# A two-layer RWKV kernel on one core: rank matmuls over 128 rows, the stack of rank rows by way of DRAM, and a new order of work

## The chip, the cores and the metric

The kernel runs on one core of a Trainium2 chip. The time is that of one execution on the device in microseconds (us), the median of the runs; all data are float32, and the matmuls marked fp32r or f32 below are single passes over such data. A core has TensorE (PE in the rows; PEld is its weight load), VectorE (DVE), ScalarE (ACT), GpSimd (POOL) and SyncE (SP), which here does nothing but issue DMAs. Each engine runs its own list of instructions in order and waits on semaphores that other engines raise.

## The reference

Two RWKV layers, one after the other, over x of 64 sequences x 64 tokens x 256 channels, with 32 heads of 8 channels and a state per sequence. Both layers compute the same up to the names of their weights:

```python
xa = ln(x, ln1);  sx = shifted(xa, state) - xa
xxx = tanh((xa + sx * maa_x) @ maa_w1).reshape(b, l, 5, 32)          # rank 32 for each of 5 inputs
xxx = einsum('blfd,fde->blfe', xxx, maa_w2)                          # the rank matmuls
xk, xw, xv, xr, xg = xa + sx * (maa + xxx)                           # for each of the five
w = exp(-exp(time_decay + tanh(xw @ td_w1) @ td_w2))
r, k, v = xr @ Wr.T, xk @ Wk.T, xv @ Wv.T;  g = silu(xg @ Wg.T)
for each token:  a = k (outer) v;  out = r . (u * a + s);  s = a + w * s     # per head, 8 x 8
og = group_norm(out) * gn_w + gn_b                                   # over the 8 channels of a head
x1 = x + (og * g) @ Wo.T
xc = ln(x1, ln2);  sx2 = shifted(xc, state) - xc
x = x1 + sigmoid((xc + sx2 * ffn_r) @ Wfr.T) * (square(relu((xc + sx2 * ffn_k) @ Wfk.T)) @ Wfv.T)
```

## The kernel before

The work is cut into 16 items: 2 layers x 8 tiles, and a tile is 8 sequences x 64 tokens = 512 tokens (TOK). An item has three stages. Stage A (steps a_...) is the layer norm, the token shift, the rank mixing, the four projections and the decay. Stage B (b_...) is the recurrence in 16 steps: an outer product and a scan on VectorE, a product on GpSimd, and reductions on TensorE after every fourth step; v is kept in DRAM (keep_v, L336) and read back widened, once per step, into four slots (widen_v, L342). Stage C (c_...) is the group norm (center, variance, three Newton rounds for the inverse root, a spread over channels), the output projection with residual, the second layer norm and the feed-forward part with its key, gate and value matmuls, the output and the store.

Each engine has a plan: rows of a tick, a step and its arguments (plan_sp L488, plan_pe L743, plan_act L986, plan_pool L1095, plan_dve L1260). An item's step is due at 1440 x item + tick, and run_slots (L261) and run_flat (L275) put the steps out in that order. Ticks reach from 0 to about 5800, so four items are in flight, and in a period of the steady state every engine does each of its steps once, for different items. The order is all that the ticks decide; when a step starts is decided by the semaphores it waits on and by what stands ahead of it on its engine. SyncE's ticks run ahead of the others' by about 1300. The openings (L1016, L1291) are steps that split the first layer's weights into a high and a low part, at the head of ScalarE's and VectorE's lists.

The rank mixing goes like this. a_rank1 puts 128 + 32 rank rows into PSUM (t0 holds those of w, k, v and r, t1 those of g in four blocks of 128 tokens); a_tanh (L825) follows; a_ranks_hi (L830, ScalarE) writes the high part hi or hi_g, a_ranks_lo (L1126, VectorE) the low part lo or lo_g. For a matmul with nearly float32 accuracy, t_stack holds for each of the five inputs 98 rows: hi, a row of ones, hi, a row of ones, lo. These rows are put in place by 24 transfers: stack_t (L310) twice with six each (hi twice and lo, for two inputs), stack_g (L324) with twelve (hi_g twice and lo_g, for four blocks). Both wait until the item before has done its ten rank matmuls (a_m). a_rank2 (L533, TensorE) multiplies the 98 rows of the weights w2 with the 98 rows of the stack, ten times per item; a_mix (L1144, VectorE) and a_mix_add (L1072, GpSimd) follow. The first of the ten waits for the w and k rows, rank2_v 0 for the v and r rows, rank2_g 0 for those of g.

In the group norm, c_variance puts the variance into columns 0 to 127 of the PSUM bank bank_n, c_var_eps (L929, ScalarE) writes variance plus epsilon into v_eps in SBUF, and c_root_seed (L1209, VectorE) reads it; columns 128 to 255 take the Newton rounds' intermediate (c_root_half, L1216).

## Time and profile before

| | |
|---|---|
| median of 3 runs | 1009.34 us (1009.33 to 1011.03) |
| profiled execution | 1009.64 us, its span 1007.8 us |
| granted TensorE clock, mean | 0.95 |
| TensorE busy | 837.8 us, 83% of the span |
| VectorE busy | 803.0 us, 80% |
| GpSimd busy | 744.9 us, 74% |
| ScalarE busy | 614.3 us, 61% |
| DMA engines' share | 41.7% |
| instructions | 13839 |

The profile is that of one execution. Its rows give times from the start of the span in us. Durations of matmuls are modelled at their ends, and a count (x4) behind a row joins neighbours of the same form. Where a row carries a bracket, it is the idle time of the engine ahead of it and who ended it, by line.

### The profile page before, as it was taken

To read this page: it belongs to the slowest core of one execution; us is meant where nothing else is said; L and a number is where in the kernel's file an instruction comes from. 1 tells how busy PE (TensorE), PEld (TensorE's weight loads), DVE (VectorE), ACT (ScalarE), POOL (GpSimd) and SP (SyncE) were. 2 spreads that over 40 slices of the span, in tenths; PEclk is the share of its full clock that TensorE was granted. 3 is DMA by queue.
4 is the path that set the end of the run, shared out by engine and by line. 5 is a ranking of instruction groups with operands and counts; after the bars stand their busy time and mean duration, and the time that the engine had idled before them with its cause. 6 is when DMAs were issued, how large, how long until landed. Compare 5 with 4: busy or idle time off the path is not lost.

```text
span 1007.8 us, 13839 instructions
## 1 busy us (share of the span) xinstructions
PE 837.8 (83%) x3424; PEld 433.3 (43%) x3424; DVE 803.0 (80%) x1125; ACT 614.3 (61%) x1669; POOL 744.9 (74%) x730
## 2 busy tenths in 40 slices
PE   2669798989899898989898989989898989765645
PEld 1223244445454444444454545444544445342433
DVE  2279999999999898989999999989898999872211
ACT  4435457586766767575858676676858584725232
POOL 2369788788888889797878889888988787853012
PEclk9798799999999999999999999999999999987758
DMA  8154534453444434474544544443535343420100
GB/s 284 39 166 128 164 98 147 127 161 113 145 137 137 136 118 140 137 222 124 155 126 145 165 151 134 133 133 118 149 123 156 112 143 117 125 84 0 43 0 21
DMA packets 97151, 127.41 MB, mean 126 GB/s; under 512 B 18984, under 2 KB 52264, under 8 KB 96816
## 3 DMA queue, kind: packets, MB, share of 16 engines
q1 hardware_dynamic: 97072, 126.53, 41.7%
q8 instruction: 28, 0.46, 0.2%
q14 instruction: 51, 0.42, 0.1%
HBM read 93.21 MB, written 17.54 MB: 110 GB/s over the span
## 4 chain that ended last, share of the span: by engine, by line
PE 49%; ACT 12%; DVE 10%; issue 9%; POOL 3%; ACTq 0%; DVEq 0%; POOLq 0%
PE bank L502 48%; ACT xc L954 2%; ACT shifted L963 2%; ACT xk L964 2%; DVE o_sb L1238 2%; POOL xk L1058 2%; ACT xk L983 2%; DVE x L1244 2%; DVE a_in L1185 2%; DVE S L1200 2%; DVE xf L1159 1%; DVE bank L1232 1%; ACT unused L779 1%; ACT unused L787 1%; PE bank L715 1%
## 5 line engine op out<-in xcount | busy, mean ns | idle before, releaser
L1089 POOL TENSOR_TENSOR rS<-S,r_sb 128x512 f32<-128x512 f32 x256 | 323.6, 1277 | 41.3 <-DVE S L1200 29.5
L1200 DVE TENSOR_TENSOR_SCAN S<-bank,a_in 128x512 f32<-128x512 f32 x256 | 307.6, 1213 | 6.4 <-issue 6.4
L502 PE MATMUL bank<-xf,wa 128*128 128x512 f32 x576 | 273.9, 608 | 8.3 <-ACT k_sb L871 4.8
L1075 POOL TENSOR_TENSOR xf<-xf,xa 128x512 f32<-128x512 f32 x160 | 187.3, 1185 | 87.2 <-DVE xf L1159 87.2
L1185 DVE TENSOR_TENSOR a_in<-bank,v_wide 128x504 f32<-128x504 f32 x256 | 167.2, 669 | 7.7 <-ACT bank L885 5.8
L502 PEld LDWEIGHTS bank<-xf,wa 128*128 128x128 f32 x576 | 104.8, 193 | 114.5 <-issue 102.9
L1159 DVE TENSOR_TENSOR xf<-bank,sx 128x512 f32<-128x512 f32 x160 | 105.3, 685 | 24.1 <-PE bank L502 22.1
L502 PE MATMUL bank<-xk,wc 128*128 128x512 f32 x128 | 68.4, 660 | 36.0 <-POOL xk L1058 34.5
L502 PE MATMUL bank<-wc,o_sb 128*128 128x256 f32 x256 | 68.1, 411 | 23.1 <-DVE x L1244 14.3
L1252 DVE SCALAR_TENSOR_TENSOR bank<-xk,bank 128x512 f32<-128x512 f32 x32 | 22.3, 696 | 80.3 <-PE bank L502 78.8
L502 PE MATMUL bank<-t_stack,w 98*128 98x512 f32 x160 | 76.1, 530 | 8.4 <-DMA t_stack<-lo 6.2
L502 PE MATMUL bank<-wc,c_two 128*128 128x256 f32 x256 | 64.6, 396 | 9.0 <-ACT xk L983 7.4
L502 PE MATMUL bank<-rS,kc 128*32 128x512 f32 x512 | 71.5, 632 | 0.5 <-POOL rS L1089 0.5
L502 PE MATMUL bank<-wc,c_one 128*128 128x256 f32 x256 | 63.3, 390 | 9.7 <-ACT xk L983 7.4
L502 PEld LDWEIGHTS bank<-wc,o_sb 128*128 128x128 f32 x256 | 48.7, 200 | 41.8 <-DVE x L1244 21.0
L1058 POOL TENSOR_TENSOR xk<-xk,shifted 128x512 f32<-128x512 f32 x32 | 37.8, 1182 | 32.3 <-ACT xk L964 32.3
L502 PEld LDWEIGHTS bank<-wc,c_two 128*128 128x128 f32 x256 | 47.1, 194 | 33.4 <-issue 17.9
L502 PEld LDWEIGHTS bank<-wc,c_one 128*128 128x128 f32 x256 | 46.0, 189 | 34.0 <-issue 29.0
L502 PE MATMUL bank<-xx,wa 128*32 128x128 f32 (+1 forms) x320 | 45.5, 361 | 16.5 <-DVE xx L1122 16.5
L502 PEld LDWEIGHTS bank<-xk,wc 128*128 128x128 f32 x128 | 23.2, 202 | 78.6 <-POOL xk L1058 46.9
L502 PE MATMUL bank<-root,kv 128*128 128x128 f32 x256 | 39.2, 301 | 15.0 <-DVE root L1224 10.2
L502 PEld LDWEIGHTS bank<-t_stack,w 98*128 98x128 f32 x160 | 30.2, 198 | 43.6 <-issue 28.1
(100 smaller groups left out, 1467.0 us busy)
## 6 DMA issues: line engine op xcount, KB each, us to landing
v_wide<-v_kept SPq DMA_DIRECT2D x256, 256.0 KB, 3.5
t_stack<-hi SPq DMA_DIRECT2D x128, 64.0 KB, 2.4
v_kept<-v_sb SPq DMA_DIRECT2D x32, 256.0 KB, 2.8
x_in<-x SPq DMA_DIRECT2D x8, 512.0 KB, 4.5
x<-x SPq DMA_DIRECT2D x8, 512.0 KB, 5.1
t_stack<-lo SPq DMA_DIRECT2D x64, 64.0 KB, 2.0
layer_out<-x SPq DMA_DIRECT2D x8, 512.0 KB, 3.5
x_in<-layer_out SPq DMA_DIRECT2D x8, 512.0 KB, 4.8
```

The source lines that it names most:

```text
L502: return pe.matmul(o, l, r, start=start, stop=stop, skip_group_check=True)
L954: act.activation(xc[:, h, :, 1:], bank_f[:, :].rearrange("p (b t) -> p b t", t=SEQ), ACT.Identity, bias=C_("ln_b", h, 1), scale=C_("ln_w", ...
L963: act.activation(shifted[:, h, :, :], xc[:, h, :, :], ACT.Copy, scale=C_("mix_k", h, 1)).then_inc(c_ksh, 1)
L964: act.activation(xk2[:, h, :].rearrange("p (b t) -> p b t", t=SEQ), xc[:, h, :, 1:], ACT.Copy, scale=keep_c[:, h:h + 1]).then_inc(c_kx, 1)
L983: act.activation(rr[:, 2 * b:2 * b + 2, :], bank_f[:, :].rearrange("p (q c) -> p q c", c=C), ACT.Tanh, scale=0.5).then_inc(c_rr, 1)
L1058: pool.tensor_tensor(o, o, shifted[:, h, :, :SEQ], ALU.add).then_inc(c_xk, 1)
L1075: pool.tensor_tensor(o, o, xa[:, h, :, 1:], ALU.add).then_inc(a_xf, 1)
L1089: pool.tensor_tensor(rS[:, i % 8, :], S[:, i % 4, :], r_sb[:, c, i // HS, :], ALU.mult).then_inc(b_rS, 1)
L1159: dve.tensor_tensor(xf[:, f % 2, h, :], in_bank_a[f"{MIX_NAMES[f]}{h}"][:, :], sx[:, h, :], ALU.mult)\
L1185: dve.tensor_tensor(cut(a_in[:, i % 4, :], 1), cut(bank_k[:, :], 0), cut(v_wide[:, i % 4, :].bitcast(F32), 0), ALU.mult).then_inc(b_a, 1)
L1200: dve.tensor_tensor_scan(S[:, i % 4, :], bank_w[:, :], a_in[:, i % 4, :], 0.0, ALU.mult, ALU.add).then_inc(b_S, 1)
L1252: dve.scalar_tensor_tensor(value, rr[:, 2 * b:2 * b + 2, :], 1.0, value, ALU.add, ALU.mult).then_inc(c_tmp, 1)
```

## The change

1. The rank weights w2 have 128 rows instead of 98 (VectorE clears the rows from 96 on at the start, ScalarE's rank2_hi waits for that), the stack's 128 rows are all set to one at the start, and a_rank2 multiplies 128 rows.
2. v_eps is a part of bank_n (columns 256 to 383) instead of a tile in SBUF.
3. stack_t and stack_g are replaced by keep_t and keep_g (hi and lo to DRAM, one transfer each) and pull_t and pull_g (from DRAM into the stack: two transfers for hi, one for lo, over all inputs or blocks at once): 10 transfers per item instead of 24. A pull waits until its kept copy has landed. The next item's hi and lo wait for the kept copies instead of the stack. rank2's first matmul waits for the six of w, k, v and r together.
4. Every tick of the five plans and of the openings is new. run_items sorts by 1440 x item + tick, as the two functions before did.

The core of the diff (the plans of GpSimd and SyncE's widenings are cut; run_items, which replaces run_slots and run_flat, and the waits that only follow a renamed semaphore are left out):

```diff
+    t_dram = nc.dram_tensor("t_kept", [2, 2, P, TOK], F32, kind="Internal").ap()
+    g_dram = nc.dram_tensor("g_kept", [2, 2, P, P], F32, kind="Internal").ap()
-        w2 = sb("w2", [RANK2_ROWS, RANK2_COLS], F32R)
+        w2 = sb("w2", [P, RANK2_COLS], F32R)
-        v_eps = sb("v_eps", [P, P])
+        v_eps = bank_n[:, 2 * P:3 * P]
-            def stack_t(n, c, pair):
+            def keep_t(n, c, part):
+                sp.wait_ge(t_stacked, count(n - 2, STACK_DMAS * 16, STACK_DMAS * 16))
+                sp.wait_ge((a_thi, a_tlo)[part], count(n, 2, 1))
+                sp.dma_start(t_dram[c, part], words((hi, lo)[part][:, :])).then_inc(t_kept[part], 16)
+            def pull_t(n, c, part):
                 sp.wait_ge(a_m, count(n - 1, 10, 10))
+                sp.wait_ge(t_kept[part], count(n, 16, 16))
+                for to in ((0, LO_ROWS), (2 * LO_ROWS,))[part]:
+                    sp.dma_start(words(t_stack[to:to + DM, MW:MG, :]),
+                                 t_dram[c, part].rearrange("(f r) t -> r f t", r=DM)).then_inc(t_stacked, 16)
-            def stack_g(n, c):
+            def keep_g(n, c, part):
+                sp.wait_ge(t_g_stacked, count(n - 2, STACK_DMAS * 16, STACK_DMAS * 16))
+                sp.wait_ge((a_thi, a_tlo)[part], count(n, 2, 2))
+                sp.dma_start(g_dram[c, part], words((hi_g, lo_g)[part][:, :])).then_inc(g_kept[part], 16)
+            def pull_g(n, c, part):
                 sp.wait_ge(a_m, count(n - 1, 10, 10))
+                sp.wait_ge(g_kept[part], count(n, 16, 16))
+                for to in ((0, LO_ROWS), (2 * LO_ROWS,))[part]:
+                    sp.dma_start(words(t_stack[to:to + DM, MG, :]).rearrange("r (q t) -> r q t", q=BLK),
+                                 g_dram[c, part].rearrange("(q r) t -> r q t", r=DM)).then_inc(t_g_stacked, 16)
             plan_sp = (
-                (998, next_x), (2441, next_t, 0), (2609, next_t, 1), (2813, next_states), (3119, switch_front),
-                (3399, next_g), (3461, front_valid), (3483, keep_v, 0), (3736, switch_rest), (3812, keep_v, 1),
+                (708, next_x), (2538, next_keep_t, 1), (2552, next_keep_t, 0), (2617, next_pull_t, 1),
+                (2620, next_pull_t, 0), (2676, next_keep_g, 1), (2757, next_keep_g, 0), (3036, next_pull_g, 0),
+                (3049, switch_front), (3333, next_states), (3417, next_pull_g, 1), (3418, front_valid),
...
-                   t_stack[0:RANK2_ROWS, f, :])\
+                   t_stack[:, f, :])\
-                    pe.wait_ge(t_wk_stacked, count(n, T_DMAS * 16, T_DMAS * 16))
+                    pe.wait_ge(t_stacked, count(n, STACK_DMAS * 16, STACK_DMAS * 16))
             def a_rank2_v(n, c, h):
-                if h == 0:
-                    pe.wait_ge(t_vr_stacked, count(n, T_DMAS * 16, T_DMAS * 16))
             plan_pe = (
...
-                (1595, a_decay1), (1727, a_rank2_v, 0), (1756, a_rank2_v, 1), (1791, a_decay2, 0),
-                (1849, a_decay2, 1), (1868, a_proj_k, 0), (1873, a_proj_k, 1), (1905, a_rank2_r, 0),
-                (1922, a_rank2_r, 1), (1960, a_proj_v, 0), (2134, a_proj_v, 1), (2217, a_rank2_g, 0),
...
-                (2604, a_proj_g, 1), (2619, a_headsum, 0), (2632, a_headsum, 1), (3927, c_center, 0),
-                (4261, c_center, 1), (4627, c_variance), (4958, c_rstd_spread, 0), (5124, c_rstd_spread, 1),
...
+                (1407, a_decay1), (1641, a_rank2_v, 0), (1978, a_rank2_v, 1), (2043, a_decay2, 0),
+                (2095, a_decay2, 1), (2122, a_proj_k, 0), (2156, a_proj_k, 1), (2250, a_rank2_r, 0),
+                (2257, a_rank2_r, 1), (2264, a_proj_v, 0), (2281, a_proj_v, 1), (2294, a_rank2_g, 0),
...
+                (2640, a_proj_g, 1), (2715, a_headsum, 0), (2737, a_headsum, 1), (4095, c_center, 0),
+                (4231, c_center, 1), (4405, c_variance), (5129, c_rstd_spread, 0), (5181, c_rstd_spread, 1),
...
             plan_dve = (
...
-                (1488, a_mix, MV, 0), (1527, a_decay_lo), (1580, a_mix, MV, 1), (2035, a_mix, MR, 0),
...
-                (4863, c_root_next, 1), (4903, c_root_half, 2), (4916, c_root_next, 2), (4973, c_scaled, 0),
-                (4999, c_gated, 0), (5047, c_scaled, 1), (5171, c_gated, 1), (5229, c_residual, 0),
...
+                (1554, a_mix, MV, 0), (1750, a_decay_lo), (1888, a_mix, MV, 1), (2251, a_mix, MR, 0),
...
+                (4795, c_root_next, 1), (4877, c_root_half, 2), (4971, c_root_next, 2), (5134, c_scaled, 0),
+                (5228, c_gated, 0), (5280, c_scaled, 1), (5282, c_gated, 1), (5384, c_residual, 0),
...
-                (60, a_sums), (450, a_squares), (912, a_norm), (1011, a_shift_row), (1018, a_affine, 0),
+                (0, a_sums), (597, a_squares), (904, a_norm), (955, a_shift_row), (964, a_affine, 0),
...
-            opening_act = ((578, decay2_hi), (851, rank2_hi), (973, rank2_l1_hi),)
+            opening_act = ((185, rank2_hi), (368, decay2_hi), (605, rank2_l1_hi),)
...
-            opening_dve = ((14, decay2_lo), (606, rank2_lo), (927, rank2_l1_lo),)
+            opening_dve = ((387, rank2_lo), (591, decay2_lo), (813, rank2_l1_lo),)
+            dve.memset(w2[96:P, :].bitcast(F32), 0.0).then_inc(w2_zero, 1)
```

## Rows read from the trace of the kernel before

**Rows 1.** Stages: from:to, length, busy PE PEld DVE ACT POOL, PEclk, DMA share, GB/s.

```profile
0.00:165.98 165.98, 115.39 (x396) 49.55 (x396) 115.35 (x154) 85.29 (x237) 107.72 (x111) 0.89 0.48 148
494.57:549.27 54.70, 49.85 (x215) 26.18 (x215) 49.89 (x70) 37.85 (x105) 46.30 (x45) 1.00 0.44 134
876.40:927.96 51.56, 31.55 (x136) 18.03 (x136) 29.98 (x43) 22.10 (x57) 25.94 (x25) 0.82 0.18 52
927.96:984.57 56.61, 32.47 (x98) 19.97 (x98) 9.09 (x17) 18.93 (x43) 8.57 (x11) 0.65 0.06 19
984.57:1007.80 23.23, 13.60 (x40) 7.60 (x40) 2.78 (x4) 3.73 (x6) 4.44 (x4) 0.87 0.07 23
```

**Rows 2.** TensorE's timeline, one period: start, us, engine, line, what; idle time before.

```profile
494.57 1.98 PE L502 MATMUL bank<-xk,wc 128*128 128x512 f32 x4 [1.92 <-POOL xk L1058]
...
501.68 0.81 PE L502 MATMUL bank<-t_stack,w 98*128 98x512 f32 x2
502.87 1.97 PE L502 MATMUL bank<-wc,c_two 128*128 128x256 f32 x8 [0.38 <-ACT xk L983]
...
505.67 1.97 PE L502 MATMUL bank<-wc,c_one 128*128 128x256 f32 x8 [0.37 <-ACT xk L983]
...
520.89 1.96 PE L502 MATMUL bank<-xf,wa 128*128 128x512 f32 x4 [0.29 <-ACT k_sb L871]
...
525.35 0.47 PE L502 MATMUL bank<-t_stack,w 98*128 98x512 f32 x1
...
529.77 1.99 PE L502 MATMUL bank<-wc,o_sb 128*128 128x256 f32 x8 [0.44 <-DVE o_sb L1238]
532.67 1.99 PE L502 MATMUL bank<-wc,o_sb 128*128 128x256 f32 x8 [0.90 <-DVE x L1244]
...
538.56 1.99 PE L502 MATMUL bank<-xx,wa 128*128 128x512 f32 x4 [0.46 <-DVE xx L1122]
```

**Rows 3.** Groups by line and form: count, busy us, mean ns, idle before and releasers.

```profile
L502 PE MATMUL bank<-t_stack,w 98*128 98x512 f32 x160 | 76.1, 530 | 8.4 <-DMA t_stack<-lo 6.2 <-DVE bonus L1166 1.4 <-DVE gate L1171 0.6
...
L502 PE MATMUL bank<-th_parts,wd 128*128 128x512 f32 x64 | 19.1, 421 | 2.4 <-DVE th_parts L1142 2.4
...
L933 ACT ACTIVATE v_eps<-bank,eps_t 128x128 f32<-128x128 f32 x16 | 6.0, 372 | 3.8 <-PE bank L502 3.8
```

**Rows 4.** SyncE's queue in the period: issues of the stack's transfers.

```profile
520.68 2.49 SPq L334 DMA_DIRECT2D t_stack<-lo_g  x4
...
546.26 1.22 SPq L322 DMA_DIRECT2D t_stack<-lo  x2
```

**Rows 5.** VectorE's timeline in the same period.

```profile
509.01 2.33 DVE L1200 TENSOR_TENSOR_SCAN S<-bank,a_in 128x512 f32<-128x512 f32 x2
...
543.91 0.68 DVE L1132 TENSOR_TENSOR lo<-bank,hi 128x512 fp32r<-128x512 f32 x1
```

**Rows 6.** The page's DMA issues: what, queue, count, KB each, median us to landing.

```profile
t_stack<-hi SPq DMA_DIRECT2D x128, 64.0 KB, 2.4
v_kept<-v_sb SPq DMA_DIRECT2D x32, 256.0 KB, 2.8
...
t_stack<-lo SPq DMA_DIRECT2D x64, 64.0 KB, 2.0
```

**Rows 7.** All transfers of v to and from DRAM, by the tile v_kept.

```profile
DMA to landing us min/median/max: 2.0/3.5/7.9
```

**Rows 8.** ScalarE's timeline in the opening.

```profile
10.60 0.62 ACT L1013 CAST wd<-S 128x512 fp32r<-128x512 f32 x1 [2.59 <-DMA S<-decay]
...
12.80 2.08 ACT L772 ACTIVATE xhat<-x_in,shift_a,rstd_a 128x256 f32<-128x256 f32 x4
15.33 1.26 ACT L1009 CAST v_wide<-rS 98x1280 fp32r<-98x1280 f32 x1 [0.45 <-DMA rS<-weights]
```

**Rows 9.** TensorE's timeline, in the opening and behind the thirteenth period.

```profile
32.19 2.41 PE L502 MATMUL bank<-t_stack,w 98*128 98x512 f32 x4 [6.19 <-DMA t_stack<-lo]
...
900.78 2.04 PE L502 MATMUL bank<-root,kv 128*128 128x128 f32 x8 [6.08 <-DVE root L1224]
```

More of the change, by code:

```diff
@@ L259, in at, with run_items @@
             return tuple((tick, step, i) for i, tick in enumerate(ticks))
-        def run_slots(eng, plan, opening=()):
-            def slot(items, parity, opening=()):
-                for tick, step, *which in sorted(plan + opening, key=lambda row: row[0] % TICKS):
-                    n = items[tick // TICKS]
-                    if n is not None:
-                        step(n, (parity + tick // TICKS) % 2, *which)
-            for s in range(ITEMS + 3):
-                items = tuple(s - j if 0 <= s - j < ITEMS else None for j in range(4))
-                slot(items, s % 2, opening if s == 0 else ())
-        def run_flat(eng, plan):
-            for s in range(ITEMS + 4):
-                for tick, step, *which in sorted(plan, key=lambda row: row[0] % TICKS):
-                    n = s - tick // TICKS
-                    if 0 <= n < ITEMS:
-                        step(n, n % 2, *which)
+        def run_items(plan, opening=(), moved=()):
+            ticks = {(n, step, *which): tick for n, tick, step, *which in moved}
+            rows = [(tick, 0, step, which) for tick, step, *which in opening]
+            for n in range(ITEMS):
+                for tick, step, *which in plan:
+                    rows.append((n * TICKS + ticks.get((n, step, *which), tick), n, step, which))
+            for _, n, step, which in sorted(rows, key=lambda row: row[0]):
+                step(n, n % 2, *which)
         block = ctx.enter_context(nc.Block())
@@ L324, in stack_g @@
-            def stack_g(n, c):
-                sp.wait_ge(a_m, count(n - 1, 10, 10))
-                sp.wait_ge(a_thi, count(n, 2, 2))
-                for q in range(BLK):
-                    rows, tokens = slice(DM * q, DM * q + DM), slice(P * q, P * q + P)
-                    for to in (0, LO_ROWS):
-                        sp.dma_start(words(t_stack[to:to + DM, MG, tokens]), words(hi_g[rows, :])).then_inc(t_g_stacked, 16)
-                sp.wait_ge(a_tlo, count(n, 2, 2))
-                for q in range(BLK):
-                    rows, tokens = slice(DM * q, DM * q + DM), slice(P * q, P * q + P)
-                    sp.dma_start(words(t_stack[2 * LO_ROWS:RANK2_ROWS, MG, tokens]), words(lo_g[rows, :])).then_inc(t_g_stacked, 16)
+            def keep_t(n, c, part):
+                sp.wait_ge(t_stacked, count(n - 2, STACK_DMAS * 16, STACK_DMAS * 16))
+                sp.wait_ge((a_thi, a_tlo)[part], count(n, 2, 1))
+                sp.dma_start(t_dram[c, part], words((hi, lo)[part][:, :])).then_inc(t_kept[part], 16)
@@ L372, in next_x, with next_keep_t, next_pull_t, next_keep_g @@
                     load_row_a(n, c)
-            def next_t(n, c, pair):
+            def next_keep_t(n, c, part):
                 if n >= 1:
-                    stack_t(n, c, pair)
-            def next_g(n, c):
+                    keep_t(n, c, part)
+            def next_pull_t(n, c, part):
                 if n >= 1:
-                    stack_g(n, c)
+                    pull_t(n, c, part)
+            def next_keep_g(n, c, part):
+                if n >= 1:
+                    keep_g(n, c, part)
+            def next_pull_g(n, c, part):
+                if n >= 1:
+                    pull_g(n, c, part)
             def next_states(n, c):
@@ L477, in _ @@
             sp.wait_ge(ones_ready, 1)
-            stack_t(0, 0, 0)
-            stack_t(0, 0, 1)
-            stack_g(0, 0)
+            keep_t(0, 0, 0)
+            keep_t(0, 0, 1)
+            pull_t(0, 0, 0)
+            keep_g(0, 0, 0)
+            pull_t(0, 0, 1)
+            keep_g(0, 0, 1)
+            pull_g(0, 0, 0)
+            pull_g(0, 0, 1)
             sp.wait_ge(wn_loaded, 16)
@@ L612, in a_rank2_g @@
                 if h == 0:
-                    pe.wait_ge(t_g_stacked, count(n, G_DMAS * 16, G_DMAS * 16))
+                    pe.wait_ge(t_g_stacked, count(n, STACK_DMAS * 16, STACK_DMAS * 16))
                     pe.wait_ge(a_stt, count(n, 10, 8))
@@ L1004, in rank2_hi @@
                 act.wait_ge(raw0_loaded, 16)
-                act.copy(w2[:, :], raw_w2[0]).then_inc(w2_hi, 1)
+                act.wait_ge(w2_zero, 1)
+                act.copy(w2[0:RANK2_ROWS, :], raw_w2[0]).then_inc(w2_hi, 1)
             def rank2_l1_hi(n, c):
@@ L1111, in _ @@
             pool.wait_ge(pow_ready, 5)
-            run_slots(pool, plan_pool)
+            moved_pool = (
+            )
+            run_items(plan_pool, (), moved_pool)
         @block.vector
@@ L1134, in a_ranks_lo @@
                 else:
-                    dve.wait_ge(t_g_stacked, count(n - 1, G_DMAS * 16, G_DMAS * 16))
+                    dve.wait_ge(g_kept[1], count(n - 1, 16, 16))
                     dve.tensor_tensor(lo_g[:, :], in_bank_a["t1"][:, 0:P], hi_g[:, :].bitcast(F32), ALU.subtract)\
```

128 lines of the change are left out of this document (64 added, 64 removed).

## Prediction

> **What bounds the kernel now.** I read the page first. No engine is full: the table above has TensorE busy 83% of the span, VectorE 80%, GpSimd 74%. So I looked for the repeat. The feed-forward's key matmul of an item starts once per item, and I call its start K (494.57 for item 6 [rows 2]). Cutting the span at the K's gives the table by stage [rows 1]: 165.98 until the first K, thirteen periods of about 54.70 (one in the middle is shown), one of 51.56, one of 56.61, and 23.23 behind the last K. 165.98 + 710.42 + 51.56 + 56.61 + 23.23 = 1007.8, and what lies around the span is 1009.64 - 1007.8 = 1.84.
>
> Thirteen equal periods are 70% of the span, so the question is what sets 54.70. In one of them TensorE is busy 49.85 and VectorE 49.89 [rows 1]. Then I read TensorE's timeline of that period for the brackets, which give the idle time before a matmul and what ended it. There are seven, 4.8 in all, which is the rest of its time: TensorE walks its list nearly without pause, and each pause is a place where it stands in order before a matmul whose operand is late. They are [rows 2]: 1.92 before the key matmul, 0.38 before the gate's second half, 0.37 before the value matmul, 0.29 before proj_v, 0.44 before the output projection's first half, 0.90 before its second, and 0.46 at rank1. A period becomes shorter only by what leaves these pauses, and longer by new ones, since the matmuls themselves are the same.
>
> **The change part by part.**
>
> *128 rows in the rank matmuls.* Ten per item. The 98-row ones have a mean of 530 ns, the 128-row ones of the decay projection, also with 512 columns, 421 [rows 3]. These means hold waits in the pipeline, so their difference is no gain; the gain is bounded by 0, and a tenth of 530 on each of ten, 0.5 per item, bounds the cost. I take 0, by the nearer row, which has the 128 rows and is the shorter one. The longer fill and the clearing of 32 rows lie in the first 10 us, ahead of the first need.
>
> *Variance in PSUM.* One ScalarE write (372 ns [rows 3]) and one VectorE read per item change their memory. The Newton rounds beside them already read and write PSUM. No row shows this operand; a tenth of a microsecond either way on a chain that ends some 8 us ahead of its user in the steady state. I take 0, and 0.1 per item as bound.
>
> *The stack through DRAM.* SyncE's issues fall from 24 to 10 per item; each occupies its queue for 0.54 to 0.62 (two in 1.22, four in 2.49 [rows 4]), so 14 x 0.6 = 8.4 us of the queue's time are given back. SyncE isn't the bound. What matters is when the rows land. Before: lo is written at 543.91 to 544.59 [rows 5], the last of the six transfers for w and k is issued at about 546.9 [rows 4] and lands 2.0 later [rows 6], about 548.9; their user, rank2, stands at 501.68 in this period and so at 556.4 in the next [rows 2]: 7.5 us of slack. After: lo is kept, then hi, one issue each (0.6), landing in 2.8 by the nearest row, v's transfer to DRAM; then three pulls, 3 x 0.6 of issue, landing in 2.4 (on-chip copy of 64 KB) [rows 6] to 3.5 (v's median) [rows 7]. 0.6 + 2.8 + 0.7 + 3.5 = 7.6 behind lo. In my walk of the new order (below) lo ends 3.25 before the next K and rank2 comes 7.25 behind it: 10.5, so about 2.9 us of slack remain with medians. v's transfers range from 2.0 to 7.9 [rows 7]; one of 5.2 instead of 3.5 still fits, two don't. While SyncE waits some 3 us for the kept copies to land, the v widenings of the item before stand behind it; there are four slots and an outer product about every 3.4 us, so a widening has 10 us for its 3.5 and the stall is covered. Without that cover it would reach VectorE's outer product in full. For g the last of twelve transfers is issued at about 522.6 [rows 4], lands some 2.0 later and is used at 525.35 [rows 2], 0.8 of slack; after, the pulls come some 5 us early. ScalarE's and VectorE's next hi and lo now wait for the kept copy alone, an item later: never late. Cost in the steady state 0, bounds -0.3 (g) to +1.5 per item (hop late by a second long landing).
>
> *The new order.* I walked the new list of every engine through one period with times from one start to the next (a scan takes 1.13, as two of them in 2.33 show [rows 5], and the other steps' times come in the same way). What TensorE's pauses become:
> - value: the group norm's second centering is moved ahead of it, 0.37 gone.
> - proj_v: the first spread of the rstd stands between it and proj_k, 0.29 gone.
> - output projection, first half: VectorE's scaling and gating now stand side by side, 0.44 gone.
> - decay2: its low part on VectorE now stands behind the output and a mix; ready about K + 21.1 against K + 20.74 of TensorE: 0.3 new.
> - Output projection's second half (0.90), gate and rank1 stay. From it to the next key it is a chain over residual, sums, rstd, norm, transpose, affine and key addition (532.67 to 549.27, 16.6 now [rows 1, 2]); the centering that stood ahead of the transpose moves behind it, where it fills part of the 1.92 before the key, and I find 16.4 to 16.6.
> So 0.37 + 0.29 + 0.44 - 0.30 + 0.05 = 0.85 per period. The pauses can't be counted as free everywhere: with all of 1.10, and 0.6 of the key's pause, the period would be 53.0; with none, 54.70. Thirteen periods: 13 x 0.85 = 11.05.
>
> *The openings.* ScalarE's first item now stands behind the weight splits: squares behind decay2_hi, which starts at 10.60 for its weights, and norm behind rank2_l1_hi, which waits until 15.33 and ends at 16.59 [rows 8]. The affine step stood behind that split too; now a norm of 2.08 and the end of two transposes (1.2 by my walk) come between: 3.3 later. The first rank2 already waits 6.19 for its stack at 32.19 [rows 9]; two hops instead of six transfers in a row add 1 to 2.3 to that, as the pull lands in 2.4 or 3.5 [rows 6, 7]. Together 3.3 + 1.7 = 5.0, between 2 (if part is hidden in the filling of the pipe) and 6.
>
> *The tail.* In the 51.56 period TensorE waits 6.08 for the last Newton round [rows 9], since scans and outer products stand between the rounds on VectorE. In the new order fewer stand there, and the spread comes about 2.1 earlier and the output projection 3: 3.0, between 0 and 4. The 56.61 and 23.23 hold one item's chain alone, at a granted clock of 0.65 and 0.87 [rows 1] (partly the 1.2 GHz level), and I leave them.
>
> Sum: 1009.64 + 5.0 - 11.05 - 3.0 = 1000.6, rounded to **1000**. It is made against the profiled run, 0.3 above the median of 1009.34. With the bounds of the three terms (2 to 6, 7 to 16, 0 to 4) the case reaches from 1009.64 + 2 - 16 - 4 = 992 to 1009.64 + 6 - 7 = 1008.6.
>
> **The rivals.**
> 1. *The order pays more.* All removed pauses count, and part of the key's: period 53.0. 1009.64 + 5 - 3 - 13 x 1.7 = 989.5. For it: the seven pauses are real, and centering as filler costs nothing. Against it: a pause that is filled early often comes back before the next late operand.
> 2. *The hop is exposed, or the order does nothing.* The stack lands 3.8 later than by medians in most items, so 0.9 beyond the slack of 2.9, and rank2 holds TensorE's whole list behind it, which eats the gain (53.85 + 0.9 = 54.75): 1009.64 + 13 x 0.05 + 5 - 3 = 1012.3. The same number comes if the change doesn't do what it says for the steady state and the pauses merely move: 54.70. For it: two transfers in a row where there was one, and v's widenings share the DMA engines (share 0.44 [rows 1]). Against it: 2.9 us of slack. It decides from a landing more than 10.5 behind lo. A copy to DRAM lands in 2.8 where a copy on chip takes 2.4, for four times the bytes [rows 6]. The Trainium skill (DMA: Bandwidth & Descriptors, the section on the anatomy of one DMA) has a rule for this side: about 2 us of each DMA are fixed, most of it the wait for the write's receipt, and a DRAM target is the heaviest. By it every pull starts behind a second receipt; were a receipt from DRAM to take 3.8 more than the row has it, the time would be this rival's 1012.3, and the trace so far agrees in direction only.
> 3. *VectorE's order becomes the bound (slower).* rank2's first matmul waits for the bank that the gate's second multiplication frees (the waits on gate and bonus in this line are 2.0 in the whole run [rows 3]). In the new order an output sum, which waits for a reduction, and an outer product stand ahead of the gate: my walk leaves 0.35 to 0.75. It decides once VectorE runs more than that late; one scan and the next step's start (two scans in 2.33 [rows 5], so 1.2 and 0.7) late, less 0.5 of slack, is 1.4 per period: 53.85 + 1.4 = 55.25, and 1009.64 + 7.2 + 5 - 3 = 1018.8. For it: VectorE is busy 49.89 of 54.70 [rows 1], as full as TensorE. Against it: by the walk it doesn't happen.
>
> **How the numbers follow.** Forecast (992 to 1008, 1000 likeliest) 0.54; rival 1 (985 to 992) 0.10; rival 2 (1006 to 1016) 0.22; rival 3 (1011 to 1022) 0.14. What a measurement can tell from no change is about 0.2%, so 1007.3 to 1011.4 is the same: 0.10, from rival 2's lower half. Faster is 0.54 + 0.10 = 0.64, slower 0.12 + 0.14 = 0.26. The range for 8 in 10 leaves out the low end of rival 1 and the upper part of rivals 2 and 3: 985 to 1014.
>
> **What would show it.** K to K in the steady state: 53.85 with the pauses before value, proj_v and the first output projection gone, and a new one of 0.3 before decay2. No TensorE wait on the stack's DMA (rival 2 has one, some 0.9 per period). No wait on gate or bonus at rank2 (rival 3). The first K 5 later, at 171; the period behind the thirteenth near 48.5. I am wrong if the sum of TensorE's waits in a period is still 4.8, or if the pauses that are gone reappear before the key.

## The result and the profile after

The changed kernel takes 973.85 us (median of 4 runs, 968.54 to 975.9) against 1009.34: ratio 0.964, interval 0.9596 to 0.9684. The forecast was 1000, range 985 to 1014. The sign was right, the size was off by a factor of four: 35 us instead of 9. The profiled run took 975.44, its span is 973.6.

The stages of the changed kernel, cut at its K's (columns as in [rows 1]):

```profile
0.00:170.75 170.75, 109.26 (x396) 49.31 (x397) 114.62 (x155) 83.54 (x237) 106.93 (x111) 0.90 0.52 157
481.66:533.47 51.81, 48.59 (x215) 26.50 (x214) 49.07 (x71) 37.23 (x105) 45.71 (x45) 1.00 0.56 160
792.58:845.41 52.83, 46.86 (x187) 25.40 (x187) 48.00 (x68) 30.00 (x79) 42.25 (x40) 0.97 0.45 134
845.41:894.89 49.48, 31.31 (x138) 17.26 (x136) 30.84 (x44) 21.70 (x58) 25.80 (x26) 0.83 0.22 70
894.89:950.38 55.49, 31.28 (x99) 19.46 (x99) 9.15 (x17) 18.65 (x43) 8.57 (x12) 0.66 0.03 10
950.38:973.60 23.22, 13.59 (x40) 7.59 (x40) 2.77 (x4) 3.73 (x6) 4.43 (x4) 0.87 0.07 23
```

The first K comes 4.8 later than the 165.98 of [rows 1]; the two stages behind the thirteenth period are 2.1 and 1.1 shorter, the last one is the same. All the rest lies in the thirteen periods: the middle one is 51.81 instead of 54.70, and 792.58 + 52.83 - 170.75 = 674.66 stands against 13 periods of 710.42. 4.8 - 35.8 - 2.1 - 1.1 = -34.2, which is the difference of the spans.

TensorE's timeline of one period, the same columns as in [rows 2]:

```profile
481.66 1.98 PE L510 MATMUL bank<-xk,wc 128*128 128x512 f32 x4
...
488.76 0.82 PE L510 MATMUL bank<-t_stack,w 128*128 128x512 f32 x2
489.95 1.97 PE L510 MATMUL bank<-wc,c_two 128*128 128x256 f32 x8 [0.37 <-ACT xk L992]
491.57 0.58 PE L510 MATMUL bank<-t_stack,w 128*128 128x512 f32 x1
491.99 1.02 PE L510 MATMUL bank<-y_sb,kc 128*128 128x512 f32 x2
492.84 1.89 PE L510 MATMUL bank<-wc,c_one 128*128 128x256 f32 x8
...
502.34 1.16 PE L510 MATMUL bank<-th_parts,wd 128*128 128x512 f32 x4 [0.62 <-DVE th_parts L1155]
...
514.93 1.89 PE L510 MATMUL bank<-wc,o_sb 128*128 128x256 f32 x8
517.69 1.99 PE L510 MATMUL bank<-wc,o_sb 128*128 128x256 f32 x8 [0.86 <-DVE x L1257]
...
523.82 2.56 PE L510 MATMUL bank<-xx,wa 128*128 128x512 f32 x20 [0.70 <-DVE xx L1136]
526.78 0.66 PE L721 MATMUL bank<-kc,c_one 128*128 128x128 f32 x4 [0.40 <-ACT c_one L780]
527.36 1.06 PE L510 MATMUL bank<-rS,kc 128*32 128x512 f32 x8
528.69 0.63 PE L721 MATMUL bank<-kc,c_one 128*128 128x128 f32 x4 [0.26 <-ACT xc L963]
```

The pauses before value, proj_v and the first output projection are gone, as forecast, and decay2 has the new one (0.62, forecast 0.30). Not forecast: the pause of 1.92 before the key is gone altogether, against two small new ones at the transposes. At rank1 the pause grew from 0.46 to 0.70. The brackets add up to 3.2 instead of 4.8, so they explain 1.55 of the 2.89. The other 1.3 is in the busy time of the same matmuls, 48.59 instead of 49.85, spread over several forms.

It helps to cut a period in two. From K to the output projection's second half: 532.67 - 494.57 = 38.10 before [rows 2], 517.69 - 481.66 = 36.03 now, 2.07 less. From there to the next K: 16.60 before, 533.47 - 517.69 = 15.78 now, 0.8 less.

### The profile page after: what moved, and what is told of

Same layout as the page of the kernel before. It is cut to its first block and busy times, and to the rows that moved or that the text cites. A ratio compares the mean times of both kernels' runs of the same rounds, so it can differ in the third digit from the quotient of the medians.

```text
span 973.6 us, 13681 instructions
## 1 busy us (share of the span) xinstructions
PE 815.6 (84%) x3424; PEld 436.9 (45%) x3424; DVE 794.2 (82%) x1126; ACT 604.5 (62%) x1669; POOL 736.3 (76%) x730
## 5 line engine op out<-in xcount | busy, mean ns | idle before, releaser
L510 PE MATMUL bank<-xf,wa 128*128 128x512 f32 x576 | 266.7, 603 | 7.5 <-POOL xf L1087 3.9
L510 PEld LDWEIGHTS bank<-xf,wa 128*128 128x128 f32 x576 | 107.7, 193 | 120.0 <-issue 101.5
L1172 DVE TENSOR_TENSOR xf<-bank,sx 128x512 f32<-128x512 f32 x160 | 107.4, 683 | 32.2 <-PE bank L510 32.1
L510 PE MATMUL bank<-t_stack,w 128*128 128x512 f32 x160 | 82.5, 556 | 16.1 <-DMA t_stack<-t_kept 9.1
L510 PE MATMUL bank<-rS,kc 128*32 128x512 f32 x512 | 67.4, 622 | 0.0
L510 PE MATMUL bank<-wc,c_one 128*128 128x256 f32 x256 | 60.9, 381 | 5.7 <-DVE x L1270 4.8
L992 ACT ACTIVATE xk<-bank 128x512 f32<-128x512 f32 x32 | 19.1, 597 | 63.7 <-PE bank L510 63.7
L510 PEld LDWEIGHTS bank<-t_stack,w 128*128 128x128 f32 x160 | 30.6, 201 | 43.8 <-issue 27.7
L787 ACT ACTIVATE unused<-x 128x256 bf16<-128x256 f32 x64 | 26.0, 409 | 34.3 <-DVE x L1257 34.3
```

Source lines behind the costliest of these rows:

```text
L510: return pe.matmul(o, l, r, start=start, stop=stop, skip_group_check=True)
L787: act.activation(unused[:, q, :], src[:, q, :], ACT.Identity, scale=-1.0 / C, accum_out=to[:, 0, q:q + 1]).then_inc(done, 1)
L992: act.activation(rr[:, 2 * b:2 * b + 2, :], bank_f[:, :].rearrange("p (q c) -> p q c", c=C), ACT.Tanh, scale=0.5).then_inc(c_rr, 1)
L1172: dve.tensor_tensor(xf[:, f % 2, h, :], in_bank_a[f"{MIX_NAMES[f]}{h}"][:, :], sx[:, h, :], ALU.mult)\
```

## The experiments

### The parts of the change one by one

Three kernels put one part of the data path into the kernel before; the fourth takes all three out of the changed kernel and leaves its order.

b_rows, 128 rows alone:

```diff
-        w2 = sb("w2", [RANK2_ROWS, RANK2_COLS], F32R)
+        w2 = sb("w2", [P, RANK2_COLS], F32R)
...
-                   t_stack[0:RANK2_ROWS, f, :])\
+                   t_stack[:, f, :])\
```

> The kernel before with one part of the change alone: the rank matmuls over 128 rows instead of 98. Theory (the gain is the order's): K to K stays 54.7, time 1009, within 2 us. Rival (rows count: the 98-row matmuls force a slower hand-over to the 128-row ones beside them): ten rank matmuls per item save 0.05 to 0.1 each, K to K 54.0 and the time near 1000. The 0.5 per item that the prediction kept as a bound on the other side would give 1016.

Measured: 1008.47, ratio 0.9987 (0.9977 to 0.9998), K to K 54.68. The groups of the rank matmuls in the changed kernel, and in a_order below, which has its order and 98 rows:

```profile
L510 PE MATMUL bank<-t_stack,w 128*128 128x512 f32 x160 | 82.5, 556 | 16.1 <-DMA t_stack<-t_kept 9.1 <-DVE gate L1184 7.0
```

```profile
L496 PE MATMUL bank<-t_stack,w 98*128 98x512 f32 x160 | 82.3, 554 | 12.5 <-DMA t_stack<-lo 6.4 <-DVE gate L1171 6.1
```

556 and 554 ns: 30 more rows cost nothing.

b_hop, the stack by way of DRAM alone, in the old order (SyncE's plan is shown; the steps themselves are those of the change):

```diff
-                (998, next_x), (2441, next_t, 0), (2609, next_t, 1), (2813, next_states), (3119, switch_front),
-                (3399, next_g), (3461, front_valid), (3483, keep_v, 0), (3736, switch_rest), (3812, keep_v, 1),
+                (998, next_x), (2441, next_keep_t, 0), (2442, next_keep_t, 1), (2609, next_pull_t, 0), (2610, next_pull_t, 1),
+                (2611, next_keep_g, 0), (2612, next_keep_g, 1), (2813, next_states), (3119, switch_front),
+                (3399, next_pull_g, 0), (3400, next_pull_g, 1), (3461, front_valid), (3483, keep_v, 0), (3736, switch_rest), (3812, keep_v, 1),
```

> The kernel before with the stack by way of DRAM alone (10 transfers instead of 24), in the old order: hi and lo are kept at the place of the first six transfers, pulled at the place of the second six, g is kept right behind and pulled where its twelve were. Theory: nothing in the steady state waits for the stack, before or after, so K to K stays 54.7 and the time 1009, up to 3 us more for the opening. Rival (the 24 issues, some 14 us of SyncE's queue per item, held back loads that TensorE's and VectorE's steps wait for): K to K falls by 0.5 to 2, time 985 to 1002.

Measured: 1012.87, ratio 1.0032 (1.0015 to 1.0049). A middle period of b_hop and its opening:

```profile
497.75:552.43 54.68, 49.84 (x214) 26.17 (x214) 49.87 (x70) 37.76 (x105) 46.28 (x45) 1.00 0.50 147
```

```profile
35.46 2.41 PE L518 MATMUL bank<-t_stack,w 98*128 98x512 f32 x4 [8.75 <-DMA t_stack<-t_kept]
```

The period is the old one, to 0.02. The first rank matmul waits 8.75 for its stack instead of 6.19 and starts 3.3 later [rows 9], and its first K is at 169.28: 3.3 late, about as much as the times differ (1012.87 against 1009.89 for the kernel before, run beside it).

b_veps, variance plus epsilon in PSUM alone:

```diff
-        v_eps = sb("v_eps", [P, P])
+        v_eps = bank_n[:, 2 * P:3 * P]
```

> The kernel before with the variance plus epsilon in PSUM alone, in the old order. Theory: two operations of 0.3 to 0.4 us per item change by at most 0.1, off the path that sets K to K: 54.7, time 1009 within 2 us. Rival (the Newton rounds feed a pause of TensorE): up to 0.3 less per period, time 1005.

Measured: 1009.76, ratio 1.0002 (0.999 to 1.0013), K to K 54.66. The ScalarE write takes 349 ns in place of 372.

a_order, the new order with the old data path (SyncE's plan is shown; the rest puts the old steps back):

```diff
-                (708, next_x), (2538, next_keep_t, 1), (2552, next_keep_t, 0), (2617, next_pull_t, 1),
-                (2620, next_pull_t, 0), (2676, next_keep_g, 1), (2757, next_keep_g, 0), (3036, next_pull_g, 0),
-                (3049, switch_front), (3333, next_states), (3417, next_pull_g, 1), (3418, front_valid),
+                (708, next_x), (2552, next_t, 0), (2617, next_t, 1), (3036, next_g),
+                (3049, switch_front), (3333, next_states), (3418, front_valid),
```

> The changed kernel with all three parts of the data path put back: 98 rows, variance plus epsilon in SBUF, the stack by 24 transfers on chip (six at the place of the kept copies, six at that of the pulls, g's twelve at the place of its first pull). What is left of the change is the new order. Theory (the order carries the gain): K to K within 0.5 of the 51.8 of the changed kernel, time 972 to 982. Rival (the order needs the fewer transfers or the 128 rows): K to K 53 or more, time 990 or more.

Measured: 969.06 (968.16 to 972.09), ratio 0.9599 (0.9581 to 0.9617). A middle period:

```profile
480.74:532.55 51.81, 48.65 (x214) 26.52 (x215) 48.79 (x71) 37.00 (x105) 45.70 (x45) 1.00 0.48 145
```

So the order carries the whole gain; the three other parts are worth nothing in a period. Alone in the old order, the hop costs 3.0 of the whole, in the opening. In the new order its first K is 1.1 later than a_order's; the times of the two kernels overlap (968.54 to 975.9 and 968.16 to 972.09), so a cost of the hop isn't shown there.

### What the order's moves are worth

In this part the measure is K to K, which agrees within 0.05 over the undisturbed periods of a run. Each of these six kernels ran once, so their times alone say little: b_center 1011.45 and b_xx 1006.63, with the kernel before at 1007.71 beside them; a_center 982.47, a_spread 985.71, a_gated 983.76 and a_c0 979.2, all above the 968.54 to 975.9 of the changed kernel.

b_center, one forecast move alone, in the kernel before:

```diff
-                (4261, c_center, 1), (4627, c_variance), (4958, c_rstd_spread, 0), (5124, c_rstd_spread, 1),
+                (4246, c_center, 1), (4627, c_variance), (4958, c_rstd_spread, 0), (5124, c_rstd_spread, 1),
```

> The kernel before with one move: the group norm's second centering on TensorE goes from behind the value matmul's first half to ahead of it, into the pause of 0.37. The prediction's price (a pause costs its bracket): K to K 54.70 - 0.37 = 54.33. Rival (a pause also costs the drain ahead of it and the slower start behind it, which no bracket shows, some 0.25): 54.1. If another engine holds the period: 54.7.

Measured: K to K 54.72. The pause of 0.37 is gone, and another has come a few matmuls on, before the value matmul's second half, which waits for VectorE's output to free its bank:

```profile
506.60 1.06 PE L502 MATMUL bank<-rS,kc 128*32 128x512 f32 x8
508.28 1.97 PE L502 MATMUL bank<-wc,c_one 128*128 128x256 f32 x8 [0.61 <-DVE x L1257]
```

It is the third case of the expectation, another engine: alone, this move is worth nothing. In the changed kernel a rank matmul and decay1 stand between the two halves of value, and the second half waits for nothing.

a_center, the same move undone in the changed kernel:

```diff
-                (4231, c_center, 1), (4405, c_variance), (5129, c_rstd_spread, 0), (5181, c_rstd_spread, 1),
+                (4240, c_center, 1), (4405, c_variance), (5129, c_rstd_spread, 0), (5181, c_rstd_spread, 1),
```

> The changed kernel with that one move undone: the second centering stands behind the value matmul's first half again. By the bracket alone: K to K 51.82 + 0.37 = 52.2. By bracket, drain and slow start: 52.4. If the new pause of 0.62 before decay2 takes it up: 51.8.

Measured: K to K 52.68, 0.86 more. TensorE's timeline there:

```profile
496.91 0.58 PE L510 MATMUL bank<-t_stack,w 128*128 128x512 f32 x1
498.10 1.96 PE L510 MATMUL bank<-wc,c_one 128*128 128x256 f32 x8 [0.61 <-ACT xk L992]
```

The bracket is 0.61. From the rank matmul's start to the next start pass 1.19, without a pause 0.42 (491.57 to 491.99 above). So the value matmul starts 0.77 later than without a pause, and 0.16 of that is no idle time in the profile: it is the rank matmul's own end, which a matmul behind it would have overlapped. And the value half behind the pause takes 1.80 to the next start, where its eight records would take 1.73 at 0.216 each: 0.07 for the slow first one. (An f32 matmul of the kernel stands in the trace as two records, and with 512 columns each takes 0.43 to the next start, where a rank matmul in fp32r is one record of 0.23; so it isn't the single pass that the first section calls it.) 0.61 + 0.16 + 0.07 = 0.84 of the 0.86. This pause costs its bracket and a quarter of a microsecond more; TensorE's busy time is 48.84 there, 0.25 more than the 48.59 of the changed kernel. The Trainium skill (TensorE: Matmul & The Clock Gate, the step-by-step section of part 2) has the reason for the first half of it: the drain of one matmul overlaps the fill of the next, so that only one with nothing behind it shows its drain. The 0.16 can't test that, since ends are modelled: without a pause, too, the rank matmul's end (491.57 + 0.58) is put 0.16 behind the next start (491.99). What is measured is the 0.77 between the starts.

a_spread, the first spread back behind proj_v's first half:

```diff
-                (4231, c_center, 1), (4405, c_variance), (5129, c_rstd_spread, 0), (5181, c_rstd_spread, 1),
+                (4231, c_center, 1), (4405, c_variance), (5150, c_rstd_spread, 0), (5181, c_rstd_spread, 1),
```

> The changed kernel with one move undone on TensorE: the first spread of the inverse root goes back behind proj_v's first half, so that proj_v follows the rank matmuls that follow proj_k. By the bracket of the kernel before: K to K 51.82 + 0.29 = 52.1. By bracket, drain and slow start (0.25 as undoing the centering showed): 52.35.

Measured: K to K 53.00, 1.18 more. The pause is there, and TensorE's busy time is 49.26 instead of 48.59:

```profile
513.74 1.03 PE L510 MATMUL bank<-t_stack,w 128*128 128x512 f32 x2
515.15 1.95 PE L510 MATMUL bank<-xf,wa 128*128 128x512 f32 x4 [0.38 <-ACT k_sb L880]
516.94 1.05 PE L510 MATMUL bank<-root,kv 128*128 128x128 f32 x8
...
520.18 1.16 PE L510 MATMUL bank<-root,kv 128*128 128x128 f32 x8
```

The bracket of 0.38 is a third of the price. Modelled end and slow start take about 0.25 as above. The move also brings back a second pause, which has no bracket. The second spread (520.18) waits for VectorE's first gating, which ends at 520.12:

```profile
519.38 0.74 DVE L1251 SCALAR_TENSOR_TENSOR o_sb<-bank,wc,gate 128x512 f32<-128x512 f32 x1
```

From the first spread to the second pass 3.24 here, and as much in the kernel before:

```profile
522.68 1.05 PE L502 MATMUL bank<-root,kv 128*128 128x128 f32 x8
...
525.92 1.16 PE L502 MATMUL bank<-root,kv 128*128 128x128 f32 x8
```

In an unbroken run the matmuls from the one to the other would take about 2.84 by their starts (the spread 0.89, half of proj_v 1.72, the rank matmul 0.23). So 0.4 is lost, of which only 0.1 is idle time in the profile, too little for a bracket. In the changed kernel both halves of proj_v stand between the two spreads, the gating is done at 510.76 and the second spread starts at 511.79. 0.38 + 0.25 + 0.4 = 1.03; the remaining 0.15 of the 1.18 is not accounted for.

a_gated, VectorE's second gating back behind a mix:

```diff
-                (5228, c_gated, 0), (5280, c_scaled, 1), (5282, c_gated, 1), (5384, c_residual, 0),
+                (5228, c_gated, 0), (5280, c_scaled, 1), (5314, c_gated, 1), (5384, c_residual, 0),
```

> The changed kernel with VectorE's second gating back behind one mix multiplication, so that scaling and gating no longer stand side by side. By the bracket of the kernel before: K to K 51.82 + 0.44 = 52.26. By bracket, drain and slow start: 52.5. If the output projection's second half waits for the residual anyway (0.86): 51.8.

Measured: K to K 52.35, 0.53 more, but not where it was forecast: the first output projection still waits for nothing, and the pause that grew is that of the transpose (1.0 instead of 0.40). 0.41 of the 0.53 are on the chain from the output projection to the next key. GpSimd's power operation in a_gated and, first, VectorE's second xx beside it:

```profile
527.57 0.74 DVE L1136 SCALAR_TENSOR_TENSOR xx<-sx,wa,xa 128x512 f32<-128x512 f32 x1
```

```profile
527.77 1.41 POOL L1040 TENSOR_TENSOR rstd_c<-veps_c,mhalf 128x4 f32<-128x4 f32 x1
```

In the changed kernel the power operation takes 1.02. The move put xx 0.2 ahead of it, and the power operation became 0.39 longer.

b_xx, the same pair in the kernel before, pulled apart:

```diff
-                (1007, a_xx_, 0), (1057, a_xx_, 1), (1139, a_ranks_lo, 0), (1212, a_ranks_lo, 1),
+                (1040, a_xx_, 0), (1057, a_xx_, 1), (1139, a_ranks_lo, 0), (1212, a_ranks_lo, 1),
```

> The kernel before with one move on VectorE: the first rank input xx goes behind the outer product that follows it. In the kernel before, xx takes 1.87 where it takes 0.74 elsewhere, while GpSimd runs a product, and the second xx lies on top of GpSimd's power operation of rstd_c, which takes 1.41 in place of 1.02. Theory (the two engines hold each other up on operands in SBUF, and the power operation lies on the chain from the output projection to the next key): its mean falls from 1.34 to 1.02 and K to K by 0.3 to 0.4, to 54.3 to 54.4. Rival (off the path): the durations fall and K to K stays 54.70.

Measured: K to K 54.10 in eight of the first twelve periods, 0.60 less, from one place in one list; the chain from the output projection to the next key is 15.99 instead of 16.59. The two operations by form, in the kernel before, in b_xx and in the changed kernel:

```profile
L1122 DVE SCALAR_TENSOR_TENSOR xx<-sx,wa,xa 128x512 f32<-128x512 f32 x32 | 41.0, 1284 | 1.4 <-POOL sx L1045 1.4
...
L1028 POOL TENSOR_TENSOR rstd_c<-veps_c,mhalf 128x4 f32<-128x4 f32 x16 | 21.5, 1342 | 1.3
```

```profile
L1122 DVE SCALAR_TENSOR_TENSOR xx<-sx,wa,xa 128x512 f32<-128x512 f32 x32 | 32.9, 1068 | 1.0 <-POOL sx L1045 1.0
...
L1028 POOL TENSOR_TENSOR rstd_c<-veps_c,mhalf 128x4 f32<-128x4 f32 x16 | 16.3, 1019 | 1.3
```

```profile
L1136 DVE SCALAR_TENSOR_TENSOR xx<-sx,wa,xa 128x512 f32<-128x512 f32 x32 | 29.5, 925 | 8.2 <-POOL sx L1057 8.2
...
L1040 POOL TENSOR_TENSOR rstd_c<-veps_c,mhalf 128x4 f32<-128x4 f32 x16 | 16.3, 1017 | 1.3
```

The means (1342, 1019, 1017 ns for the power operation) move as forecast, and the gain is larger than forecast, since the pause of 0.46 at rank1 goes with the shorter xx and the transposes come earlier. The new order took this collision out as well; nothing in the diff says so. Over the whole run b_xx keeps little of the 0.60: its other four periods are 55.6 to 56.0 long (the last section has them), the thirteen together are 709.6 against 710.4 before, and its one time is 1.1 below that of the kernel before beside it.

a_c0, the first centering back ahead of the transposes:

```diff
-                (2640, a_proj_g, 1), (2715, a_headsum, 0), (2737, a_headsum, 1), (4095, c_center, 0),
+                (2640, a_proj_g, 1), (2715, a_headsum, 0), (2737, a_headsum, 1), (3954, c_center, 0),
```

> The changed kernel with one move undone on TensorE: the first centering, which stands just ahead of the key matmul, goes back ahead of the second layer norm's transposes. There it fills the pause of 0.40 ahead of the transpose and holds the chain to the next key up by some 0.5; behind it the key matmul has no cover. If the cover is what took the key's pause of 1.92 away: K to K 52.3 to 52.8 with a pause at the key of 0.5 or more. If the chain has slack by now: 51.8.

Measured: K to K 52.28, 0.46 more, and the pause before the key is back:

```profile
538.10 1.98 PE L510 MATMUL bank<-xk,wc 128*128 128x512 f32 x4 [0.95 <-POOL xk L1070]
```

Both halves of the first reading are there: the transposes come later behind K (45.63 against 45.12 for the first, 47.27 against 47.03 for the second), and the key has lost its cover.

### The opening, and one more move

o_open, a_order with the old order of the openings:

```diff
-            opening_act = ((185, rank2_hi), (368, decay2_hi), (605, rank2_l1_hi),)
+            opening_act = ((600, decay2_hi), (601, rank2_hi), (910, rank2_l1_hi),)
-            opening_dve = ((387, rank2_lo), (591, decay2_lo), (813, rank2_l1_lo),)
+            opening_dve = ((14, decay2_lo), (606, rank2_lo), (927, rank2_l1_lo),)
```

> The new order with the data path of before (98 rows, 24 transfers, variance plus epsilon in SBUF) and the old order of the openings: the first item's squares and norm stand ahead of the weight splits again. The prediction priced the openings at 3.3: the first K at 166 instead of 169.6, K to K 51.8, time 969 - 3.5 = 965.5. Rival (the steady order's own start sets the first K): 169.6 and 969.

Measured: 965.14 (963.11 to 970.06), ratio 0.9576 (0.9543 to 0.9609), first K at 167.48 against 169.64 in a_order. By the medians it is the fastest kernel here, though its interval meets that of the changed kernel and of a_order. The first K's are those of single profiled runs; see the account of the opening below for how far they scatter.

o_decay, o_open with the decay's low part earlier on VectorE:

```diff
-                (1554, a_mix, MV, 0), (1750, a_decay_lo), (1888, a_mix, MV, 1), (2251, a_mix, MR, 0),
+                (1553, a_decay_lo), (1554, a_mix, MV, 0), (1888, a_mix, MV, 1), (2251, a_mix, MR, 0),
```

> The kernel o_open with one more move: VectorE's low part of the decay ahead of the mix multiplication that it stood behind, against the pause of 0.62 before decay2. By the bracket alone, 0.62 less per period; by bracket, drain and slow start, 0.87: K to K 51.2 or 50.9, time 957 or 953. Rival (VectorE, busy 49.1 of 51.8, is the bound by now and the pause comes back elsewhere): K to K 51.6 or more, 963 or more.

Measured: 971.77 (967.2 to 974.25), ratio 0.962 (0.9583 to 0.9657), K to K 52.01 instead of 51.79. The times of the two kernels overlap; K to K sets them apart. The pause before decay2 is gone and has come back one step on, as the rival said:

```profile
499.18 1.36 PE L496 MATMUL bank<-th_parts,wd 128*128 128x512 f32 x4
501.04 3.67 PE L496 MATMUL bank<-xf,wa 128*128 128x512 f32 x8 [0.49 <-DVE xf L1159]
```

VectorE's list decides here; what stands earlier on it makes something else late.

## Why the prediction was right and wrong

**Right: the rows, the variance, the hop.** All three were taken at 0 in a period, and b_rows, b_veps and b_hop show 54.66 to 54.68. The hop's slack was well worked out. In the changed kernel the kept copies and the pulls of one item:

```profile
478.63 0.33 SPq L306 DMA_DIRECT2D t_kept<-lo  x1
479.06 0.38 SPq L306 DMA_DIRECT2D t_kept<-hi  x1
...
480.73 1.40 SPq L312 DMA_DIRECT2D t_stack<-t_kept  x3
```

and what they take to land, by the page:

```profile
t_stack<-t_kept SPq DMA_DIRECT2D x48, 256.0 KB, 4.3
...
t_kept<-hi SPq DMA_DIRECT2D x16, 256.0 KB, 2.2
t_kept<-lo SPq DMA_DIRECT2D x16, 256.0 KB, 2.0
...
g_kept<-hi_g SPq DMA_DIRECT2D x16, 64.0 KB, 4.0
g_kept<-lo_g SPq DMA_DIRECT2D x16, 64.0 KB, 4.5
```

The copy to DRAM was priced at 2.8 and took 2.0 to 2.2, the pull at 3.5 and took 4.3. The last pull's issue starts at 481.7, so it lands by the median at 486.0, 7.4 behind lo's copy (7.6 forecast), and rank2 stands at 488.76: 2.8 of slack (2.9 forecast). The rule of the Trainium skill that spoke against the hop (DMA: Bandwidth & Descriptors, the section on the anatomy of one DMA, which is that of DMAs issued by GpSimd, where these are SyncE's), a heavier receipt from DRAM, is neither borne out nor refuted: the copies of hi and lo to DRAM land as soon as the 2.0 to 2.4 of the copies on chip [rows 6], with four times the bytes, but g's copies to DRAM, of 64 KB, take 4.0 and 4.5. In b_hop, at another place in the queue, the copies of hi and lo took 3.5 and 3.1; what moves them by more than a microsecond is not shown.

**Right: opening and tail.** The opening was priced at 5.0; the first K came 4.8 later. The split was 3.3 for its order and 1.7 for the hop; measured are 169.64 - 167.48 = 2.2 for the order (o_open), 170.75 - 169.64 = 1.1 for the hop (a_order), and 167.48 - 165.98 = 1.5 for the rest of the new order, which the working had at nothing. These are single runs, and the parts are no larger than the scatter: the first K of the five kernels with the order of before and no hop lies between 163.7 and 166.6, that of the five with the whole change or one move of it undone between 170.7 and 172.3. So a first K some 5 later is shown, and the split of it is not. The tail was priced at 3.0 in the fourteenth stage and gave 2.1; the spread came 2.3 earlier behind K (2.1 forecast: 900.78 - 876.40 [rows 1, 9] against 867.52 - 845.41, from the trace of the changed kernel), the output projection 2.4 instead of 3. The 1.1 of the stage after it is no gain: a_order's is 48.96 long at a granted clock of 0.79, where the changed kernel's is 55.49 at 0.66, with the same work.

```profile
894.16:943.12 48.96, 24.80 (x99) 16.31 (x99) 9.08 (x17) 18.68 (x43) 8.56 (x12) 0.79 0.03 11
```

The times of the changed kernel lie as far apart (968.54 to 975.9), and the two lower ones have the higher mean clocks (0.96 and 0.963 against 0.95). That it is this stage in them too is argued, not shown; the intervals of a_order and of the changed kernel overlap.

**Wrong: the term 13 x 0.85.** That the order carries the gain was right; its size was not. The thirteen periods gave 35.8, so the term should have been 13 x 2.75. The sum in a period failed in three places.
1. *A pause was priced at its bracket.* 0.37 and 0.29 were to be gained at value and proj_v; undone, they cost 0.86 and 1.18. A bracket leaves out 0.25 around the pause (0.84 for the one of 0.61), and at proj_v the kernel before had a second pause of 0.4, ahead of the second spread, that no bracket shows. The start-to-start times with which I walked the list already held these times, as if they were work. So TensorE's 49.85 was taken for work that no order can change, and 1.3 of it was not. It isn't a quarter microsecond for each pause that went, since there are six brackets in a period where there were seven: undoing the two moves puts 0.25 (a_center) and 0.67 (a_spread) of the busy time back, and where the rest lies no run separates. The 0.86 and 1.18 make 2.04, where the first part of the period became 2.07 shorter; that these agree is partly luck, as that part also lost the 0.44 at the output projection and took on the 0.62 before decay2.
2. *The chain from the output projection to the key was taken as fixed, 0.05 of gain.* It lost 0.8. Two means in the profile of before spoke against it, and I read only rows: xx at 1284 ns with a shortest of 735, and the power operation of rstd_c at 1342 where the same operation for rstd_a takes 1020. They were two engines holding each other up. b_xx gains 0.60 in a period at full clock by that alone, and a_gated puts 0.41 of the chain's 0.8 back.
3. *The cover for the key's pause was put at a part of 0.05.* a_c0 prices it at 0.46.
The other two terms were wrong, too, and small: decay2's new pause is 0.62, not 0.30, and the first output projection's 0.44 went, but not through the gating (a_gated: it stays away with the gating put back).

The undone moves, 0.86 + 1.18 + 0.53 + 0.46, and b_xx with 0.60, are more than 2.89 in all. They overlap (a_gated brings back the collision that b_xx removes) and they don't add up, as b_center shows: a move that is worth 0.86 in one order is worth nothing in the other. The new order as a whole is what was measured; how much of it each single move is worth depends on the rest.

**The rivals.** Rival 1 (the order pays more) was the right direction, and its bound of 53.0 was too high for reasons 1 and 2: it counted brackets. Rival 2 didn't come: in the thirteen periods there is one wait of 0.3 on the stack's DMA (at 748.5), in a period that is no longer than the others; 8.8 of the 9.1 in the group shown under b_rows lie in the opening. Rival 3 didn't come: no wait on gate or bonus at rank2 in the periods (the 7.0 in that group lie in the opening, at 82.55 and 128.78), although VectorE is at 49.07 of 51.81.

## What to carry to other kernels

Where TensorE waits in order, price a pause by the starts of the matmuls around it against an unbroken run, and not by its bracket: in a_center that was 0.25 on top of 0.6, and in a_spread a pause of 0.4 had no bracket at all. Before taking a duration for a step as given, compare an operation's mean with its shortest and with the same operation elsewhere: a difference is often another engine, and a different order can take it away. And walk an order as a whole: a single move into a pause may only shift it to the next late operand.

## What the runs showed of the hardware

VectorE's xx, which has two inputs in SBUF, and GpSimd's operations on SBUF hold each other up when they meet in some orders. xx took 1.87 in place of 0.74 when it began at 535.38 in the kernel before, with GpSimd at work without a break from 534.42 to 536.70, for most of it on the product in the second row:

```profile
535.38 1.87 DVE L1122 SCALAR_TENSOR_TENSOR xx<-sx,wa,xa 128x512 f32<-128x512 f32 x1
```

```profile
535.42 1.28 POOL L1089 TENSOR_TENSOR rS<-S,r_sb 128x512 f32<-128x512 f32 x1
```

The 4-column power operation took 1.41 in place of 1.02 when it began 0.2 behind an xx (a_gated), but 1.02 when it began 0.04 ahead of one (522.98 against 523.02 in the changed kernel), and that xx took its 0.74; so in all thirteen periods where the two meet. The Trainium skill (SBUF — State Buffer, the section on the two separate sides) says that the pair of ports that the two engines share is an exclusive lock for the whole of an instruction, and that the one that starts first has it. The first two cases agree in who waits, though a full block would have made them some 0.2 longer than they are (2.06 and 1.56, from the ends 536.70 and 528.31 and the undisturbed 0.74 and 1.02). By the rule as written the xx of the third should have waited for the power operation, and it didn't; no run here shows why.

A pause of 1.92 before the key can have a second price. In b_xx four of the first twelve periods are 55.6 to 56.0 long instead of 54.1; the 2 us behind K in an ordinary period and in such a one:

```profile
547.99:549.99 2.00, 2.00 (x5) 1.04 (x6) 1.56 (x3) 1.62 (x4) 1.62 (x2) 1.00 0.61 197
...
602.09:604.09 2.00, 2.00 (x3) 0.96 (x4) 1.55 (x3) 1.62 (x4) 1.90 (x2) 0.62 0.73 221
```

The granted clock is 0.62 for that stretch, so TensorE ran part of it at the lower of its two levels, 1.2 GHz. It had been idle for 1.9 ahead of both, so the pause alone doesn't decide it: the kernel before has a pause of 1.9 or more ahead of every one of its thirteen periods, and their granted clock is 1.00 throughout. What tells the two cases apart no run here shows. The changed kernel, which has no pause at the key, has no such period: its first twelve are all 51.8.
